# Layer 0's mixture in 256-row blocks with the up weights stationary and the weights fetched per block

## The edit

Layer 0's mixture goes by blocks of 256 rows ("doubles") of one expert, at least 5 and at most 12. The up weights are the stationary operand, in 8 chunks of 128 hidden features, and the 256 gathered and turned rows are the moving one; so the hidden features come out on the partitions, gelu takes the bias per partition, and writes what the down matmuls read. The down bias, scaled by VectorE, is added in the scaling of the result. Each double's weights (4,360 columns) are loaded for it once the routing is known: the first 5 by SyncE to five places, any more by GpSimd into a place that came free. Only the last 128 rows of the last double are added on the chip. In layer 1, an extra block's two 64-row halves are now added by two indirect DMAs, one after the other. Layer 1's expert 1 is loaded at the end of layer 0's mixture.

```diff
+PAIR = 2 * P
+DOUBLES = (2 * TOK + EXPERTS[0] * (PAIR - 1)) // PAIR
+SURE = -(-2 * TOK // PAIR)
+        def load_double(eng, d, loaded):
+            e = eng.value_load(be_i[0:1, d:d + 1], min_val=0, max_val=8)
+            eng.dma_start(double(d, 0, SLOT0), a["experts0"][bass.ds(e, 1), :, :].rearrange("o p n -> (o p) n")
+                          ).then_inc(loaded, 16)
 # SyncE
-            for s in range(1, 7):
-                sp.dma_start(slot(s, 0, 4096), a["experts0"][s]).then_inc(in_experts[0], 16)
+                if L == 0:
+                    sp.wait_ge(s_slots[0], 1)
+                    for d in range(SURE):
+                        load_double(sp, d, in_double[d])
-                    sp.wait_ge(s_down[0], NT)
-                    load_expert(1)
+            sp.wait_ge(s_last, 1)
+            load_expert(1)
             load_expert(2)
             load_expert(3)
 # GpSimd, layer 0
+                for d in range(SURE - 1):
+                    gather(d + 2)
+                    if d == SURE - 2:
+                        with g.If_cmp(used, SURE, 'IS_GT'):
+                            weights(SURE)
+                    add(2 * d)
+                    add(2 * d + 1)
+                def last(d):
+                    add(2 * d)
+                    g.wait_ge(s_add[0], 16 * (2 * d + 1))
+                    g.sem_inc(s_added, 1)
 # GpSimd, layer 1
+                    for i, x in enumerate(add_columns(b)):
+                        if b >= 1:
+                            g.wait_ge(s_add[1], added(b) + 16 * i)
+                        g.indirect_dma_start(
+                            a["sums"][1], bass.IndirectOffsetOnAxis(add_i[:, x:x + 1].bitcast(U32), 0),
+                            ys[b % 2], None, compute_op=ALU.add).then_inc(s_add[1], 16)
 # TensorE
+                    for f in range(8):
...
+                        for c in range(2):
+                            last = mm(PS[:, UP_BANK[f % 4], 0:PAIR], double(d, c * 1024 + f * P, P), xbT0[d % 2][:, c, :],
+                                      start=(c == 0), stop=(c == 1))
+                        last.then_inc(s_up[0], 1)
+                def down(d, j):
...
+                    for f in range(8):
+                        last = mm(PS[:, 4 + j, 0:D], hT[d % 2][:, f, j * P:(j + 1) * P], double(d, 2048 + f * D, D),
+                                  start=(f == 0), stop=(f == 7))
+                    last.then_inc(s_down[0], 1)
+                def step(d, last):
+                    if not last:
+                        up(d + 1)
+                        if d + 2 < DOUBLES:
+                            turn_rows(d + 2)
+                    down(d, 0)
+                    down(d, 1)
 # ScalarE
+                        nc.scalar.activation(hT[d % 2][:, f, :], PS[:, UP_BANK[f % 4], 0:PAIR], ACT.Gelu,
+                                             bias=double(d, 4096 + D + f, 1)).then_inc(s_act[0], 1)
 # VectorE
+                        STT(ys[j], PS[:, 4 + j, 0:D], w_slot[:, b:b + 1], bdw[j], ALU.mult, ALU.add
+                            ).then_inc(s_yev[0], 1)
```

More of the change, by code:

```diff
@@ L225, in tower, with double, blocks_used, double_steps @@
         s_hot, s_last, s_out = sem("s_hot"), sem("s_last"), sem("s_out")
+        def double(d, off, n):
+            at = SLOT + d % SURE * SLOT0 + off
+            return W[:, at:at + n]
+        def load_double(eng, d, loaded):
+            e = eng.value_load(be_i[0:1, d:d + 1], min_val=0, max_val=8)
+            eng.dma_start(double(d, 0, SLOT0), a["experts0"][bass.ds(e, 1), :, :].rearrange("o p n -> (o p) n")
+                          ).then_inc(loaded, 16)
+        def blocks_used(L, eng, least, most):
+            eng.wait_ge(s_slots[L], 1)
+            return eng.to_reg(eng.value_load(be_i[0:1, BLOCKS_USED:BLOCKS_USED + 1], min_val=least, max_val=most))
+        def double_steps(eng, first, step):
+            first()
+            for d in range(SURE - 1):
+                step(d, False)
+            used = blocks_used(0, eng, SURE, DOUBLES)
+            def rest(d):
+                if d == DOUBLES - 1:
+                    step(d, True)
+                    return
+                with eng.If_cmp(used, d + 1, 'IS_GT'):
+                    step(d, False)
+                    rest(d + 1)
+                with eng.Else():
+                    step(d, True)
+            rest(SURE - 1)
+        def add_columns(b):
+            return [b] if b < EXPERTS[1] else [b, b + MORE]
+        def added(b):
+            return 16 * (b + max(0, b - EXPERTS[1]))
         def ring_slot(u):
@@ L233, in load_unit, with block_steps @@
                           ).then_inc(loaded, 16)
-        def block_steps(L, eng, first, step, unrolled=False):
+        def block_steps(eng, first, step, unrolled=False):
             first()
@@ L264, in rest @@
                 with eng.Else():
-                    step(b, b % 2, BLOCKS[L] - 1)
+                    step(b, b % 2, BLOCKS[1] - 1)
             rest(ALWAYS - 1)
@@ L417, in onehots, with move_doubles, gather, weights @@
                 last.then_inc(s_onehot_pool[L], 1)
-            def move_blocks(L):
+            def move_doubles():
+                def gather(d):
+                    if d >= 2:
+                        g.wait_ge(s_xtr[0], d - 1)
+                    for b in (2 * d, 2 * d + 1):
+                        g.indirect_dma_start(
+                            xb0[b % 4], None, a["xn"][0],
+                            bass.IndirectOffsetOnAxis(gather_i[:, b:b + 1].bitcast(U32), 0)).then_inc(s_xb[0][d % 2], 16)
+                def weights(d):
+                    g.wait_ge(s_down[0], 2 * (d - SURE) + 2)
+                    if d > SURE:
+                        g.wait_ge(in_double_more, 16 * (d - SURE))
+                    load_double(g, d, in_double_more)
+                def add(b):
+                    g.wait_ge(s_yev[0], b + 1)
+                    if b >= 1:
+                        g.wait_ge(s_add[0], 16 * b)
+                    g.indirect_dma_start(
+                        a["sums"][0], bass.IndirectOffsetOnAxis(add_i[:, b:b + 1].bitcast(U32), 0),
+                        ys[b % 2], None, compute_op=ALU.add).then_inc(s_add[0], 16)
+                g.wait_ge(s_xn[0], 16 * NT)
+                g.wait_ge(s_index[0], 1)
+                gather(0)
+                gather(1)
+                g.wait_ge(s_index[0], 2)
+                g.wait_ge(s_acc[0], 16 * NT)
+                used = blocks_used(0, g, SURE, DOUBLES)
+                for d in range(SURE - 1):
+                    gather(d + 2)
[4 more added lines that the diff above has]
+                    add(2 * d + 1)
+                def rest(d):
+                    if d == DOUBLES - 1:
+                        last(d)
+                        return
+                    with g.If_cmp(used, d + 1, 'IS_GT'):
+                        if d + 2 < DOUBLES:
+                            gather(d + 2)
+                            with g.If_cmp(used, d + 2, 'IS_GT'):
+                                weights(d + 2)
+                        add(2 * d)
+                        add(2 * d + 1)
+                        rest(d + 1)
+                    with g.Else():
+                        last(d)
+                def last(d):
+                    add(2 * d)
+                    g.wait_ge(s_add[0], 16 * (2 * d + 1))
+                    g.sem_inc(s_added, 1)
+                rest(SURE - 1)
@@ L430, in add @@
                 def add(b):
[L431 to L441, removed]
+                    g.wait_ge(s_yev[1], b + 1)
@@ L474, in last @@
                 def last(b):
[L475 to L477 removed]
+                    g.wait_ge(s_add[1], added(b))
                     g.sem_inc(s_added, 1)
@@ L745, in shared_down, with turn_rows @@
                     last.then_inc(s_shdown, 1)
-            def rows_turn(L, b, par, k):
-                more = 0 if L == 1 and par == 0 else 16
-                pe.wait_ge(s_xb[L][par], b // 2 * 16 + more if isinstance(b, int) else (b - par) * 8 + more)
+            def turn_rows(d):
+                pe.wait_ge(s_xb[0][d % 2], 32 * (d // 2 + 1))
+                if d >= 1:
+                    pe.wait_ge(s_xtev[0], d)
+                for j in range(2):
+                    for c in range(2):
+                        last = nc.tensor.transpose(PS[:, 7, c * PAIR + j * P:c * PAIR + (j + 1) * P],
+                                                   xb0[(2 * d + j) % 4][:, c * P:(c + 1) * P], ident)
+                last.then_inc(s_xtr[0], 1)
@@ new lines, in doubles, with up, first @@
+            def doubles():
+                def up(d):
+                    if d < SURE:
+                        pe.wait_ge(in_double[d], 48)
+                    else:
+                        pe.wait_ge(in_double_more, 16 * (d - SURE + 1))
+                    pe.wait_ge(s_xtev[0], d + 1)
+                    for f in range(8):
+                        if 8 * d + f >= 4:
+                            pe.wait_ge(s_act[0], 8 * d + f - 3)
```

(129 more changed lines are left out.)

311 lines of the change are left out of this document (128 added, 183 removed).

## The computation

```python
scores = sigmoid(x_flat @ gate_w.T + gate_bias)      # 8 experts, 576 tokens
top_scores, top_idx = top_k(scores, 2)
top_scores = top_scores / (top_scores.sum(-1, keepdims=True) + 1e-06)
h1 = einsum('th,efh->etf', x_flat, Wu) + bu[:, None, :]    # 256 -> 1024
a1 = gelu(h1)
y = einsum('etf,ehf->eth', a1, Wd) + bd[:, None, :]        # 1024 -> 256
combined = einsum('te,eth->th', w, y)                      # plus a shared expert, for all tokens
# the inputs: gate_w = normal * (0.02 / sqrt(256)), gate_bias = normal * 0.1; x_flat is layer-normed
```

## Baseline

| | |
|---|---|
| time, median of 3 runs | 397.83 us (397.74 to 398.79) |
| the profiled execution's own time | 398.91 us |
| its span | 397.2 us |
| PE (TensorE matmul) busy | 377.1 us, 95% |
| DVE (VectorE) / ACT (ScalarE) / POOL (GpSimd) busy | 171.3 / 92.6 / 110.8 us |
| share of PE in the chain that ended last | 87% |
| indirect adds into layer 0's sums, into the output | 9, 11 |
| mean granted TensorE clock | 0.995 |

### One profiled run, no edit

The page is one execution under the profiler, slowest core; times in us unless marked ns, Lnnn a source line. Parts: engine busy times, 40 slices in busy tenths (PEclk is TensorE's granted clock), DMA queues, the critical chain, the costliest instruction groups (busy, mean ns, idle before and its releaser), DMA issues.

```text
span 397.2 us, 6194 instructions
## 1 busy us (share of the span) xinstructions
PE 377.1 (95%) x2198; PEld 250.9 (63%) x2199; DVE 171.3 (43%) x480; ACT 92.6 (23%) x212; POOL 110.8 (28%) x101
## 2 busy tenths in 40 slices
PE   8988999999999999999988999999899999999975
PEld 4656777677745655556665666666567777765543
DVE  0479884463301122111137289765853232222332
ACT  1042333343021111112213356423111111111100
POOL 0074300612111222222114586011231324223310
PEclk9999999999999999999999999999999999999998
DMA  7799943930044122441129549759053889887213
GB/s 262 217 422 434 423 184 96 396 101 1 28 144 196 29 30 33 152 140 26 18 53 376 201 118 390 307 195 358 17 167 126 279 307 330 315 278 252 31 27 121
DMA packets 20446, 75.26 MB, mean 189 GB/s; under 512 B 3915, under 2 KB 14556, under 8 KB 17084
## 3 DMA queue, kind: packets, MB, share of 16 engines
q1 hardware_dynamic: 16428, 69.17, 46.5%
q0 software_dynamic: 3984, 5.64, 7.6%
HBM read 68.30 MB, written 6.50 MB: 188 GB/s over the span
## 4 chain that ended last, share of the span: by engine, by line
PE 87%; DVE 8%; issue 2%; ACT 2%; DMA 1%; SPq 0%; DVEq 0%; ACTq 0%
PE psum L802 23%; PE psum L831 17%; PE psum L649 5%; PE psum L818 5%; PE psum L743 5%; PE psum L728 4%; PE psum L895 4%; PE psum L576 3%; PE psum L593 3%; PE psum L518 3%; PE psum L631 2%; PE psum L671 2%; PE psum L753 2%; PE psum L805 2%; PE psum L559 1%
## 5 line engine op out<-in xcount | busy, mean ns | idle before, releaser
L802 PE MATMUL psum<-expert_slots,row_buffers 128*128 128x352 f32 (+2 forms) x320 | 100.0, 499 | 1.1 <-ACT row_buffers L1023 1.1
L831 PE MATMUL psum<-expert_slots,phase_buffers 128*128 (+2 forms) x340 | 71.3, 393 | 2.8 <-DVE phase_buffers L1393 2.8
L802 PEld LDWEIGHTS psum<-expert_slots,row_buffers 128*128 128x128 f32 (+1 forms) x320 | 46.5, 174 | 31.7 <-issue 17.8
L831 PEld LDWEIGHTS psum<-expert_slots,phase_buffers 128*128 128x128 f32 (+1 forms) x340 | 55.1, 183 | 12.9 <-issue 3.1
L1030 ACT ACTIVATE phase_buffers<-psum 128x352 f32<-128x352 f32 (+1 forms) x44 | 23.1, 525 | 152.9 <-PE psum L802 80.1
L1414 DVE TENSOR_SCALAR phase_buffers<-psum,slot_weights 128x256 f32<-128x256 f32 x22 | 10.6, 484 | 74.8 <-PE psum L835 51.2
L1393 DVE COPY phase_buffers<-psum 128x512 f32<-128x512 f32 (+1 forms) x44 | 25.1, 612 | 27.1 <-PE psum L818 27.1
L404 POOL TENSOR_TENSOR expert_slots<-phase_buffers,consts 128x576 f32<-128x576 f32 x24 | 29.1, 1233 | 22.2 <-PE psum L593 17.0
L434 POOL DMA_INDIRECT out<-phase_buffers,add_index x11 | 17.5, 1590 | 60.0 <-DMA out<-phase_buffers,add_index 38.5
L426 POOL DMA_INDIRECT row_buffers<-normalized,gather_index x23 | 23.0, 999 | 38.0 <-PE psum L753 14.2
L434 POOL DMA_INDIRECT sums<-phase_buffers,add_index x9 | 14.3, 1585 | 61.5 <-DVE phase_buffers L1414 61.5
(11 more groups left out here) (186 smaller groups left out, 446.3 us busy)
## 6 DMA issues: line engine op xcount, KB each, us to landing
expert_slots<-in_experts SPq DMA_DIRECT2D x17, 2176.0 KB, 8.9
expert_slots<-in_experts SPq DMA_DIRECT2D x9, 2048.0 KB, 17.6
expert_slots<-in_patches SPq DMA_DIRECT2D x6, 288.0 KB, 3.9
phase_buffers<-values SPq DMA_DIRECT2D x12, 144.0 KB
normalized<-xln SPq DMA_DIRECT2D x8, 128.0 KB, 8.7
out<-h SPq DMA_DIRECT2D x8, 128.0 KB, 4.4
expert_slots<-in_tok_w SPq DMA_DIRECT2D x6, 128.0 KB, 4.2
attn_bias<-in_attn_bias SPq DMA_DIRECT2D x2, 288.0 KB, 3.3
```

The lines of the kernel that those rows point to most:

```text
L802: last = mm(PS[rows, bank, 0:seg], xbT[par][:, c, rows], W[:, bass.ds(off, seg)], start=(c == 0), stop=(L == 1 and c == 1))
L831: last = mm(y[rows, :], actT[:, f * P + rows.start:f * P + rows.stop], W[:, bass.ds(at + base + f * D, D)], start=(f == 0), stop=(L == 1 a ...
```

## A guess before measuring

TensorE was taken to bound layer 0's mixture (busy 93.28 of 94.40 us). Six doubles, 86.5 us, save 7.9; 6.4 come back, so about 1.5 us faster: 396.3 us, expected between 390.5 and 402.

## On the chip

New time over old: 1.025, so slower.

The changed kernel took 408.36 us (407.64 to 409.0), the kernel before 398.31 us in the same comparison: a ratio of 1.025, 95% interval 1.021 to 1.028. It is slower by some 10 us.

The account below looks back on a forecast made before the run.

Parts of the forecast that it names:

- another microsecond: Layer 0's gathers and layer 1's later loads together: may cost another microsecond of the time saved.
- The step on the number of doubles: Layer 0's mixture: ten blocks from three or so experts, two with an odd number, make six doubles; 85% likely.
- the prior from the gate's spread: Layer 0's gate: logits spread by about 0.02, biases by 0.1, so few experts take nearly all rows.
- The prediction's figure for five doubles: Whole kernel, if layer 0's mixture had five doubles instead of six: some 382 us.
- The cost of a double: TensorE in layer 0's mixture: 13.84 us of matmuls plus about 0.7 for turning and gaps, 14.5 against 18.6 us.
- The last add of layer 0: End of layer 0's mixture: add waits for half of the last double, starts later; about 2.3 us exposed.
- The second add in layer 1: End of layer 1: the second half's add follows the first before the reading back; about 2 us more.
- The sixth double's late weights: Layer 0's mixture: weights issued only after the third double's adds, may come about a microsecond late.

## Afterwards

### Why the prediction was wrong

The forecast was 396.3 us, a little faster, with 390.5 to 402 as its range: six doubles of 14.5 us save 7.9 us of TensorE's time, and 6.4 come back in exposed adds, late weights, gathers and loads. The change measured 408.4 us, about 10 us slower than the kernel before.

**The main cause.** TensorE waited for gathered rows that GpSimd, which works in order, issued too late: behind a wait for the sums' stores, and then behind two accumulating adds, the second of which waits until the first has landed (3.7 us or more). With GpSimd's gathers put ahead of these and nothing else altered, the changed kernel took 394.3 us instead of 408.4, which is 1.0% less than the kernel before. That is 14.1 us, more than the whole slowdown. In the trace of the changed kernel it is idle time of 5.6, 1.0, 1.1 and 3.0 us at the turning of the gathered rows, and the lower clock that follows the two long gaps (16 recorded matmuls in 4.73 and 5.16 us instead of 3.47): 13.7 us together, of which 6.9 belong to the wait for the stores and 4.7 to the last gap, in which TensorE waited for rows of a sixth double that did not exist. The prediction gave the gathers, together with layer 1's later loads, "another microsecond", without following what stands ahead of a gather in GpSimd's queue. That term failed: it measured 20.0 us, 14.1 for the gathers and 5.9 for the loads (below). It missed that the third gather comes after the wait for the sums' stores, and that these stand behind five weight loads on SyncE's queue: they landed after 9.7 us (median) where it had been 1.8. Letting the sums go ahead of three of the loads gained nothing (409.1 us): the gap at the third gather shrank from 5.6 to 1.9 us, but the loads then ran beside the first add, which landed after 10.4 us, and TensorE stood still for 7.7 us a little later. What cured it was to have neither that wait nor the adds in front of a gather that TensorE needs soon.

**The second cause.** The same term held layer 1's later loads. With three expert loads issued at the end of layer 0's mixture instead of two, the values' stores of layer 1's attention landed after 8.3 us, not 2.7, and the first softmax result was turned 6.0 us later in relation to the layer norm before it. With one of the three loads moved behind the values' round trip the kernel took 402.5 us, 5.9 less (4.7 of them at that softmax in its trace; another 1.6 were a clock that stayed at its full level in layer 1's first block, which happened in one other run as well where the stores were late too, at 6.8 us). The Trainium skill's page "DMA: Bandwidth & Descriptors", section "Queues, rings and completion order", says that each DMA engine consumes the descriptors of one issuer's ring in order; by that rule a small store waits for the loads issued before it, and the trace agrees: one load of 2.2 MB more in front, 5.6 us more to landing. With both waits taken away the kernel took 388.3 us, 20.0 less, which is the sum of the two.

**The step on the number of doubles.** Six were expected, at 85%; there were five (ten scaled halves in the trace). This error was in the change's favour by one double, 14.25 us, and hid how far the waits had been underestimated. Ten 128-row blocks with an even number for every expert make five; the prior from the gate's spread could not exclude that. The prediction's figure for five doubles was some 382 us, and the kernel takes 382.9 once both waits and the split adds are taken away. That they agree is in part luck: the 382 still hold 3 us for the second add and the sixth double's weights, which that kernel does not pay, so the same sum would give it 379. Against the remaining 4 us stands in its trace a later start: the mixture's first up matmul comes at 116.0, not 112.9, and TensorE idles for 1.2 and 0.4 us before it, waiting for gathered rows.

**What was right.** The cost of a double: 14.5 us expected, 14.25 measured where TensorE isn't held, against 18.6 for two of the old blocks. Matmuls of 256 columns with the up weights stationary cost what they were priced at. The last add of layer 0, now only half a double ahead of the end: 2.3 us expected, and 2.6 measured (3.4 us from the one-hot matmuls to the first addition, against 0.8). The second add in layer 1: 2 us expected; 2.8 in the trace, by the same two instants at the end of the kernel (3.6 against 0.8); 3.9 us by the run that goes back to one add, so that term was too small by up to a factor of two. The sixth double's late weights were not put to the test, since there was no sixth double.

**Where 10 us come from.** By the same instants in both traces: start of the mixture +1.7 us (the first gathers, beside the weights' loads, landed after up to 11.3 us; with only two of the five loads issued early it began at 112.8, as in the kernel before), the mixture -6.6, its end +3.0, the values +6.0, the rest of attention 1 +1.7, the first blocks of layer 1's mixture +1.6 (the granted clock was 0.69 from 295 to 300 us), its last part +0.4, the end +2.3. That is 10.1 us. The -6.6 would have been about -21: with the gathers ahead, the mixture lasts 74.3 us against 95.2.

### What to carry to other kernels

When an engine works in order, list what stands before each transfer in its queue, waits included, and compare it with the moment at which the consumer needs the transfer; here a wait that concerned only the adds was enough to hold a gather back by 19 us (it left at 129.1 us, and at 110.4 once the order was changed). When blocks get larger, each block brings more serial transfers per step, so ask anew how far ahead the prefetch has to run, and do not only count the compute; here the waits went when each gather was issued up to two doubles earlier. Where the number of blocks depends on the data, look also at what is prefetched past the last one: a transfer for a block that does not exist can hold up one that does. Moving bulk loads to a later moment puts them beside, or in front of, the small transfers of that moment: check every one of those, and expect the gap to move rather than close if only the loads are shifted.

### What the runs showed of the hardware

A small indirect transfer suffers beside bulk loads, even from another issuer. The gathers of 128 KB landed after 2.9 us (median) before the change, and after 8.3 us (median of six, the slowest 11.3) around the time when the weights ran at some 400 GB/s; an accumulating add landed after 3.7 us alone and after 10.4 us beside them. The Trainium skill, "DMA: Bandwidth & Descriptors", section "Issuing engines are not separate DMA queues", says that transfers of all issuers run on the same 16 DMA engines and interleave; the trace agrees, and puts the price at a factor of about three.

TensorE's clock was at its full level in all of layer 0's mixture before, and again with the gathers ahead; with idle time of 5.6 and of 3.0 us in it, the stretches after these gaps were granted 0.81 and 0.82 on average, while gaps of 1.0 us, and one of 1.9 us in the run with the sums stored first, left it at 1.00. So a gap cost more than its length: 1.3 and 1.7 us more, in the next 16 recorded matmuls alone.

Short idle times need not act in the same way twice. Ahead of the down work of layer 1's first block TensorE idles for 1.2 to 1.5 us and, a little later, for 0.9 us, in the changed kernel and in all six variants of it. In three traces (the changed kernel, the one with the gathers ahead, the one with the single add) the 12 recorded matmuls behind it took 4.43 to 4.54 us, in the other four 2.86. A difference of 1.6 us between two single traces can be this alone.
